# Reordering low parts, paddings, lists and copies in a routed-expert and attention kernel on one core

## The chip, the cores and the metric

The kernel runs on 1 core of one Trainium2 chip. The metric is the device time of one execution in microseconds (us); of several executions the median is given.

## What is computed

x has the shape (8, 512, 128), float32. Four blocks follow one another, each on a layer norm of x and added to x:

```python
x = x + attn_a(layernorm(x))   # linear attention: 16 heads of 8, softmax over k^T v (8x8 a head), w_out, + its input
x = x + ffn(layernorm(x))      # 8 experts (128 -> 512 -> 128, gelu), the 2 best of each token, + input, layer norm
x = x + attn_b(layernorm(x))   # causal softmax attention: 16 heads of 8, 512 positions
x = x + ffn(layernorm(x))      # the same experts again
```

In `attn_b`, `attn = softmax(where(causal, q k^T / sqrt(8), -max))`, `out = attn v`, then the output projection. In `ffn`, the router's two largest logits are put through a softmax; each of the two experts' outputs is weighted with its share, and the token itself is added ahead of the last layer norm.

## The kernel before, in words

The program is written by hand for five engines, each with a queue of its own in a fixed order; semaphores tie the queues together. B = 8 batches of L = 512 tokens in T = 4 tiles of 128 partitions. It has five stages.

**Stage A: linear attention and routing** (`A_STEPS`, i = 0 to 11, one step a batch, several batches in flight). In step i VectorE finishes batch i-2 (`x1_sum`, statistics of the next layer norm), norms batch i (`norm("la")`), takes the logits of batch i-3 (`router_1`), the maxima for the softmax of batch i-1 (`ktv_max`), and so on to `slots(i - 3)`. TensorE turns the normed rows of batch i (`turn`, L1379), then multiplies by the weights (`kv_q`, L1387 and L1392), which needs `xnT`: ScalarE's copy `xn_ready` of the turned rows, with the layer norm's scale and bias. ScalarE's order in a step is `ratios(i - 3)`, `softmax_exp(i - 1)`, `xn_ready(i)`, `residual(i)`, `h_copy(i - 2)`, `lin_copy(i - 1)`, `q_bias(i)`. GpSimd raises variances to the power -1/2 (`rstd`, L370) and scatters the rows of a batch to its experts' places in HBM (`scatter`, L380): eight indirect DMAs a batch. All ScalarE operations go through one helper and are recorded at L701.

**Expert stages** (`experts(0)` behind stage A, `experts(1)` behind stage B). The scattered rows lie in 39 tiles (NT) of 256 rows (TS), each of one expert. Per tile: SP loads the rows (`load_tile`, five tiles ahead, NX = 5), ScalarE's queue loads the weights, TensorE turns the rows (L1465), multiplies up (L1474, 8 products), ScalarE applies gelu, TensorE multiplies down (L1483, 16 products), VectorE adds the bias and multiplies by the row's share (L1106, L1112) and works out where the rows go (`dests`, L1091 to L1100), GpSimd scatters them back (`y_scatter`, L389, six buffers). In iterations 2 to 9 GpSimd also adds the last norm's bias to x (`bias_x`, L399), in 4 to 7 of `experts(1)` it scatters the last batch, one tile of 128 tokens each. Which expert and which rows a tile has comes from a table that VectorE works out and TensorE's products with 0/1 matrices spread. In the second expert stage an early list, made from the first seven batches, serves the first 21 tiles (N1 = 21), and the full table the rest. Each expert's region must end in padding rows: `pad_ends` issues eight DMAs on SP's queue, one an expert, each behind a register load from the table. SP's queue for `experts(1)` (`first` is NT, tiles count from NT):

```python
for n in range(first + NX, first + NT):
    if n == NT + 9:
        pad_ends(1)
    if n == NT + N1:
        sp.wait_ge(S["table"], at("table", 1, PER["table"]))
        wait(sp, "scattered1", B, 0)
        sp.wait_ge(S["padded"], at("padded", 1, 16 * E))
        sp.wait_ge(S["spare_filled1"], 16)
    load_tile(n)
```

**Stage B: softmax attention** (`B_STEPS`, s = 0 to 137, one step a head, 128 heads; b, r = divmod(s, 16)). TensorE computes the scores of head s twice: once with queries as rows (`logits`, L1543), from which VectorE takes the row maxima (`maxima`, L1223, four operations of up to 512 columns and a read of the accumulator), and six steps later with keys as rows (`pairs`, L1555 and L1559), after the maxima of four heads were turned (`spread_maxima`, `turn(spread)`, L1379) and subtracted from the stacked queries (`max_into_q`, L1242, written `q_stack`). ScalarE takes the exponentials of `pairs`, and TensorE multiplies by the values (`values`, L1570). The stacked keys and queries are held as a high part and a low part: ScalarE copies the projection out of PSUM rounded (`k_hi`, `q_hi`), VectorE subtracts that from the projection (`low_part`, L1211), SP stores both to HBM and loads them laid out for the heads. For batch b+1 this happens within the heads of batch b: its norm's turn at r = 9, the k product at r = 10, q at r = 12, v at r = 14, all through PSUM bank 5 (`TURN`) save v. The same bank serves `turn(spread)` at every r = 1 modulo 4, `rank` at r = 3 (read by `slots`, r = 4, L973 to L982) and the router's logits. A product into the bank waits for the reader of what it held, in the order in which TensorE issues them (`free`). Besides, VectorE has in each batch `x3_sum(b - 1)` at r = 12 (behind the output projection, L1587, r = 11), and the combination and norms of the expert stage before. In a step VectorE's order is `max_into_q`, `x3_sum`, `maxima`, `spread_maxima`, then the rest, with `low_part` at r = 11 (k) and r = 12 (q), and `slots` at r = 4. The early list's `early_tiles` stands at s = 133 and `early_lists` at s = 136, with `counts` at 132 and `tile_list` at 135 on TensorE.

**Last stage.** For each batch SP loads the two shared-out rows of each token, VectorE adds them (`last_combine`, L1183), takes statistics (`last_stats`), GpSimd the power (`rstd("z")`, L370), VectorE the negative of mean times that (`last_shift`, L1194, 128x4), ScalarE norms (`last_norm`), GpSimd multiplies and adds (`last_affine`, L429, L433), SP stores. VectorE's order is combine(i), shift(i-1), stats(i); GpSimd's is power(b), affine(b-1).

## Time and profile before

| | us |
|---|---|
| median of 3 runs | 1007.96 (1007.59 to 1008.05) |
| the profiled execution | 1004.67 |
| its span | 1002.9 |
| TensorE busy | 800.0 (80%) |
| VectorE busy | 661.3 (66%) |
| ScalarE busy | 425.4 (42%) |
| GpSimd busy | 414.9 (41%) |
| mean granted clock of TensorE, of full speed | 0.905 |
| stage A, first expert stage | 0 to 174, to 325 |
| stage B, second expert stage, last stage | to 787, to 952, to 1003 |

PE is TensorE, PEld its weight loads, DVE VectorE, ACT ScalarE, POOL GpSimd, SP SyncE; SPq and ACTq are the queues that issue DMAs. A row of a timeline has the start, the duration (both us), the engine, the line, the operation, what it writes and reads, how many were merged, and in square brackets the idle time of the engine ahead of it with what ended it. Matmul spans include the pipeline, so that neighbours overlap by some tenths of a us.

### The profile page before, as it was taken

How to read it: one execution, taken by the hardware profiler on the slowest of the kernel's cores; microseconds unless marked ns; L12 is line 12 of the kernel's file. 1: busy time of each engine (PE TensorE's matmuls, PEld its weight loads, DVE VectorE, ACT ScalarE, POOL GpSimd, SP SyncE). 2: the span in 40 equal slices, each digit the busy share in tenths (PEclk: the TensorE clock that was granted, in tenths of full speed). 3: DMA queues.
4: the chain of work that ended last, by engine and by line, in shares of the span. 5: the costliest groups of instructions: out<-in, count | busy, mean ns of one | idle time of the engine just before them, and what ended most of it. 6: DMA issues, size and time to landing. Idle time of an engine off the chain costs nothing.

```text
span 1002.9 us, 19265 instructions
## 1 busy us (share of the span) xinstructions
PE 800.0 (80%) x5477; PEld 623.3 (62%) x5477; DVE 661.3 (66%) x3039; ACT 425.4 (42%) x910; POOL 414.9 (41%) x420
## 2 busy tenths in 40 slices
PE   2666740999999699899989899898998678999900
PEld 2444530999999456665656566565665567999800
DVE  3677661484564778888788979797875363444466
ACT  1332310444344155555555555555555333344313
POOL 7547675385564201004040321314032276555556
PEclk9868755899999599999999999999999898999955
DMA  2311115577775522212323231312210565777453
GB/s 66 106 39 44 38 44 174 183 227 238 245 233 195 168 85 84 75 54 95 96 80 99 61 122 43 122 47 88 65 44 14 178 207 173 234 239 232 144 163 99
DMA packets 80776, 123.96 MB, mean 124 GB/s; under 512 B 12384, under 2 KB 51296, under 8 KB 80672
## 3 DMA queue, kind: packets, MB, share of 16 engines
q1 hardware_dynamic: 60352, 57.66, 18.7%
q10 hardware_dynamic: 11232, 46.17, 14.7%
q0 software_dynamic: 9088, 18.89, 5.4%
q8 instruction: 46, 0.75, 0.3%
q14 instruction: 58, 0.48, 0.2%
HBM read 84.83 MB, written 37.85 MB: 122 GB/s over the span
## 4 chain that ended last, share of the span: by engine, by line
PE 64%; DVE 18%; issue 8%; POOL 3%; DMA 3%; ACT 2%; SPq 1%; ACTq 0%; DVEq 0%; POOLq 0%
PE bank L1474 14%; PE bank L1483 13%; PE bank L1570 7%; PE bank L1543 7%; PE bank L1555 6%; DVE masked L1223 4%; PE bank L1379 3%; PE bank L1387 3%; PE bank L1559 2%; PE bank L1465 2%; POOL xg L380 2%; DVE l_st L870 2%; PE bank L1420 1%; ACT arena L701 1%; DVE z_st L870 1%
## 5 line engine op out<-in xcount | busy, mean ns | idle before, releaser
L1223 DVE CUSTOM_DVE_ANT_0 masked<-bank,mask 128x512 bf16<-128x512 f32 (+3 forms) x512 | 223.0, 487 | 63.8 <-PE bank L1543 62.7
L701 ACT ACTIVATE arena<-bank 128x512 f32<-128x512 f32 (+1 forms) x392 | 200.5, 528 | 137.0 <-PE bank L1559 122.5
L701 ACT ACTIVATE scratch<-bank,arena 128x256 f32<-128x256 f32 x312 | 123.5, 474 | 171.3 <-PE bank L1474 164.6
L1543 PE MATMUL bank<-k_alone,q_stack 128*128 128x512 f32 (+3 forms) x512 | 175.5, 388 | 9.9 <-DMA k_alone<-k_rows 5.1
L1555 PE MATMUL bank<-q_stack,k_alone 128*128 128x512 f32 (+3 forms) x512 | 157.8, 350 | 4.6 <-ACT arena L701 2.5
L380 POOL DMA_INDIRECT xg<-H,slot x128 | 124.4, 972 | 89.4 <-DVE slot L982 54.3
L1483 PEld LDWEIGHTS bank<-arena,scratch 128*128 128x128 f32 x1248 | 151.6, 192 | 4.1
L1474 PE MATMUL bank<-arena 128*128 128x256 f32 x624 | 153.5, 390 | 0.0
L1483 PE MATMUL bank<-arena,scratch 128*128 128x128 f32 x1248 | 151.8, 275 | 0.0
L389 POOL DMA_INDIRECT yg<-arena,dest x104 | 100.4, 966 | 92.0 <-DVE row_share L1100 71.3
L1474 PEld LDWEIGHTS bank<-arena 128*128 128x128 f32 x624 | 116.4, 197 | 13.7 <-issue 0.2
L1543 PEld LDWEIGHTS bank<-k_alone,q_stack 128*128 128x128 f32 x512 | 94.5, 205 | 20.5 <-DVE hmax L1223 9.3
L1555 PEld LDWEIGHTS bank<-q_stack,k_alone 128*128 128x128 f32 x512 | 88.4, 193 | 29.7 <-issue 25.2
L370 POOL TENSOR_TENSOR z_rs<-z_ve,minus_half 128x4 f32<-128x4 f32 x16 | 18.9, 1180 | 205.7 <-DVE z_ve L876 205.2
L1559 PE MATMUL bank<-later,ident_b 128*128 128x128 bf16 (+1 forms) x384 | 96.4, 251 | 0.0
L1106 DVE TENSOR_TENSOR arena<-bank,arena 128x256 f32<-128x256 f32 x52 | 22.0, 424 | 84.8 <-PE bank L1483 84.7
L1570 PE MATMUL bank<-arena,V 128*32 128x512 f32 (+3 forms) x1024 | 75.5, 435 | 0.6 <-ACT arena L701 0.6
L389 POOL DMA_INDIRECT yg<-z,dest x52 | 50.1, 963 | 56.1 <-DVE row_share L1100 45.8
L701 ACT ACTIVATE scratch<-bank 128x512 f32<-128x512 f32 x55 | 32.3, 597 | 91.6 <-PE bank L1570 59.3
L1465 PE MATMUL bank<-ident,arena 128*128 128x128 f32 x156 | 31.8, 287 | 40.2 <-DMA arena<-xg 38.5
L1559 PEld LDWEIGHTS bank<-later,ident_b 128*128 128x128 bf16 x384 | 37.4, 97 | 41.7 <-issue 27.2
L370 POOL TENSOR_TENSOR l_rs<-l_ve,minus_half 128x4 f32<-128x4 f32 x24 | 25.0, 1044 | 89.1 <-DVE l_ve L876 89.0
(213 smaller groups left out, 1098.6 us busy)
## 6 DMA issues: line engine op xcount, KB each, us to landing
arena<-in_experts ACTq DMA_DIRECT2D x78, 578.0 KB, 3.9
arena<-xg SPq DMA_DIRECT2D x78, 132.0 KB, 3.1
q_stack<-q_rows SPq DMA_DIRECT2D x32, 256.0 KB, 2.6
k_alone<-k_rows SPq DMA_DIRECT2D x128, 64.0 KB, 2.5
yl<-yg SPq DMA_DIRECT2D x24, 256.0 KB, 3.6
k_rows<-parts SPq DMA_DIRECT2D x24, 256.0 KB, 2.4
q_rows<-parts SPq DMA_DIRECT2D x24, 256.0 KB, 2.2
xg<-pad_rows SPq DMA_DIRECT2D x16, 132.0 KB, 2.8
```

The costliest lines, as they stand in the source:

```text
L370: nc.gpsimd.tensor_tensor(rs[:, n % 2, 0:c], ve[:, 0:c], minus_half[:, 0:c], ALU.pow).then_inc(S[k + "_rstd"], 1)
L380: nc.gpsimd.indirect_dma_start(xgs[n // B][:, :], bass.IndirectOffsetOnAxis(slot[:, n % 2, t, c:c + 1], 0), H[:, b, t, :], None,).then_inc ...
L389: nc.gpsimd.indirect_dma_start(yg[:, :], bass.IndirectOffsetOnAxis(dest[k][:, c:c + 1], 0), y_[k][:, c, :], None,).then_inc(S[f"y_scattere ...
L701: return nc.scalar.activation(out_, in_, fn, **kw).then_inc(S[name], 1)
L1223: nc.vector.tensor_tensor_reduce(out=masked[:, done[0] % 2, 0:m], in0=src[:, c:c + m], in1=mask[:, L - m:L], scale=1.0, scalar=NEG, op0=AL ...
L1465: ins = nc.tensor.transpose(bank[4][:, c * P:(c + 1) * P], xs[k][:, c, 0:P], ident[:, :])
L1474: nc.tensor.matmul(bank[f][:, 0:TS], w_cur[k][:, f * P:(f + 1) * P], xT[n % 2], start=True, stop=True).then_inc(S["up"], 1)
L1483: ins = nc.tensor.matmul(bank[6 + n % 2][:, c * P:(c + 1) * P], g_[n % 2][:, f, c * P:(c + 1) * P], w_cur[k][:, F + f * P:F + (f + 1) * P] ...
L1543: ins = nc.tensor.matmul(ASK[u][:, c0:c0 + (qt + 1) * P], q_stack[:, n % RK, qt * P:(qt + 1) * P], k_alone[:, n % RK, h % 4, 0:(qt + 1) * ...
L1555: nc.tensor.matmul(to[:, c0:c0 + L - kt * P], k_alone[:, n % RK, h % 4, kt * P:(kt + 1) * P], q_stack[:, n % RK, kt * P:L], start=kt == kt ...
L1559: nc.tensor.matmul(tri, ident_b[:, :], later[:, None, :].to_broadcast([P, len(kts), P]), start=False, stop=True, skip_group_check=True).th ...
L1570: ins = nc.tensor.matmul(PV[j * HS:(j + 1) * HS, kt * P:L], V[:, b % 2, kt, 4 * g + j, :], probs(4 * n + j, a, a + L - kt * P), start=kt = ...
```

## The change

ScalarE copies the turned rows (`xn_ready`) ahead of the ratio and the exponential in stage A. In stage B the two low parts and the slots stand ahead of the head's maxima on VectorE, and the q product and its copy move from r = 12 to r = 11. The early list moves from s = 133 and 136 to 132 and 133, its product on TensorE from 135 to 133. `pad_ends(1)` moves from the load of tile 9 to that of tile 17. The last norm's shift becomes two products of tensors, with a tile of -1 that is filled once, in the place of one `scalar_tensor_tensor`; ScalarE waits for the second.

```diff
--- before.py
+++ after.py
@@ -188,6 +188,7 @@
         topi = sb("topi", [P, T, E], U32)
         topf = sb("topf", [P, T, 2])
         gap, ratio, one_more = sb("gap", [P, T]), sb("ratio", [P, T]), sb("one_more", [P, T])
+        less_rs, minus_one = sb("less_rs", [P, T]), sb("minus_one", [P, T])
         less_mean = sb("less_mean", [P, 2, T])
         chosen = sb("chosen", [P, T, 2, E])
         picks = sb("picks", [P, 2, T, E], BF16)
@@ -280,7 +281,7 @@
         sem("table", 15)
         sem("early", 15)
         sem("listed", 1)
-        sem("table_const", 6)
+        sem("table_const", 7)
 
         sem("xs_turned", 1)
         sem("xT_copied", 1)
@@ -297,7 +298,7 @@
         for k in range(NL):
             sem(f"last_loaded{k}", 32)
         sem("last_combined", 2)
-        sem("last_shift", 1)
+        sem("last_shift", 2)
         sem("last_normed", T)
         sem("last_affine", 2)
         sem("end_affine", 2)
@@ -578,7 +579,7 @@
                 for k in range(NX):
                     load_tile(first + k)
                 for n in range(first + NX, first + NT):
-                    if n == NT + 9:
+                    if n == NT + N1 - 4:
                         pad_ends(1)
                     if n == NT + N1:
                         sp.wait_ge(S["table"], at("table", 1, PER["table"]))
@@ -807,7 +808,7 @@
 
             def last_norm(b):
                 rs = ln["z"][3]
-                ac.wait_ge(S["last_shift"], at("last_shift", b, 1))
+                ac.wait_ge(S["last_shift"], at("last_shift", b, 2))
                 for t in range(T):
                     act(z_last[b][:, t, :], z_last[b][:, t, :], ACT.Identity, "last_normed",
                         scale=rs[:, b % 2, t:t + 1], bias=less_mean[:, b % 2, t:t + 1])
@@ -821,12 +822,13 @@
             for k in ("g", "b", "bq"):
                 ac.wait_ge(S["ld_" + k], 16)
             for i in A_STEPS:
+                if i < B:
+                    xn_ready(i)
                 if 0 <= i - 3 < B:
                     ratios(i - 3)
                 if 0 <= i - 1 < B:
                     softmax_exp(i - 1)
                 if i < B:
-                    xn_ready(i)
                     residual(i)
                 if 0 <= i - 2 < B:
                     h_copy(i - 2, bank[7])
@@ -844,7 +846,7 @@
                         misc_copy(hT2[:, :], TURN, "t2_turned", "t2_copied", b + 1, ("v_mm", b, 1))
                     if r == 10:
                         misc_copy(k_hi, TURN, "k_mm", "k_hi", b + 1, ("kq_stored", b, 16 * 6))
-                    if r == 12:
+                    if r == 11:
                         misc_copy(q_hi, TURN, "q_mm", "q_hi", b + 1, ("kq_stored", b, 16 * 6))
                     if r == 14:
                         v_copy(b + 1, BACK)
@@ -1078,7 +1080,8 @@
                 nc.vector.tensor_scalar(b_mat[:, :], b_col[:, 0:1].to_broadcast([P, P]), float(SPARE), None, ALU.add
                                         ).then_inc(S["table_const"], 1)
                 nc.vector.memset(moved[:, :], 0.0).then_inc(S["table_const"], 1)
-                ve.wait_ge(S["table_const"], 6)
+                nc.vector.memset(minus_one[:, :], -1.0).then_inc(S["table_const"], 1)
+                ve.wait_ge(S["table_const"], 7)
 
             def turn_copy(n):
                 ve.wait_ge(S["xs_turned"], at("xs_turned", n, 1))
@@ -1191,9 +1194,10 @@
                 _, mv, _, rs = ln["z"]
                 ve.wait_ge(S["z_rstd"], at("z_rstd", B + b, 1))
                 wait(ve, "last_normed", b - 2, T)
-                nc.vector.scalar_tensor_tensor(out=less_mean[:, b % 2, :], in0=mv[:, b % 2, :, 0], scalar=-1.0,
-                                               in1=rs[:, b % 2, 0:T], op0=ALU.mult, op1=ALU.mult
-                                               ).then_inc(S["last_shift"], 1)
+                nc.vector.tensor_tensor(less_rs[:, :], rs[:, b % 2, 0:T], minus_one[:, :], ALU.mult).then_inc(S["last_shift"], 1)
+                ve.wait_ge(S["last_shift"], at("last_shift", b, 1))
+                nc.vector.tensor_tensor(less_mean[:, b % 2, :], mv[:, b % 2, :, 0], less_rs[:, :], ALU.mult
+                                        ).then_inc(S["last_shift"], 1)
 
             def last_half(k):
                 b, ts = B - 1, slice(k * T // 2, (k + 1) * T // 2)
@@ -1312,6 +1316,13 @@
                 n = (s - 5) // 4
                 if s % 4 == 1 and 0 <= n < B * NG:
                     max_into_q(n)
+
+                if r == 11 and 0 <= b + 1 < B:
+                    low_part(k_lo, TURN, k_hi, "k", b + 1)
+                if r == 12 and 0 <= b + 1 < B:
+                    low_part(q_lo, TURN, q_hi, "q", b + 1)
+                if r == 4 and 0 <= b - 2 < B:
+                    slots(B + b - 2, TURN)
                 if r == 12 and 0 <= b - 1 < B:
                     x3_sum(b - 1)
                 if 0 <= s < NHEADS:
@@ -1331,10 +1342,6 @@
                     if r == 8:
                         wait(ve, "t2_turned", b, 1)
                         norm("l2", nrm2, X[:, b + 1, :, :], b + 1)
-                    if r == 11:
-                        low_part(k_lo, TURN, k_hi, "k", b + 1)
-                    if r == 12:
-                        low_part(q_lo, TURN, q_hi, "q", b + 1)
                 n = (s - LAG - 7) // 4
                 if (s - LAG - 7) % 4 == 0 and 0 <= n < B * NG:
                     normalize(n)
@@ -1346,11 +1353,9 @@
                         router_1(B + b - 2, TURN)
                     if r == 2:
                         router_2(B + b - 2)
-                    if r == 4:
-                        slots(B + b - 2, TURN)
+                if s == NHEADS + 4:
+                    early_tiles(TURN)
                 if s == NHEADS + 5:
-                    early_tiles(TURN)
-                if s == NHEADS + 8:
                     early_lists(TURN)
             x3_sum(B - 1)
             experts(1)
@@ -1632,7 +1637,7 @@
                         turn(nrm2, 5, "t2_turned", b + 1, ("t2_copied", b + 1, 1))
                     if r == 10:
                         project(wk, b + 1, 5, "k_mm", ("k_lo", b + 1, 1))
-                    if r == 12:
+                    if r == 11:
                         project(wq, b + 1, 5, "q_mm", ("q_lo", b + 1, 1))
                     if r == 14:
                         project_v(b + 1, 4)
@@ -1657,7 +1662,7 @@
                     rank(B + b - 2, 5)
                 if s == NHEADS + 4:
                     counts(1, 5)
-                if s == NHEADS + 7:
+                if s == NHEADS + 5:
                     tile_list(1, 5)
             pe.wait_ge(S["o_normed"], at("o_normed", NG * B - 1, 1))
             turn(o, 4, "o_turned", B - 1, ("o_copied", B - 1, 1))
```

## Rows read from the trace of the kernel before

**Rows 1.** Stage A: length, busy PE, PEld, DVE, ACT, POOL, clock, DMA share, GB/s.
```profile
0.00:170.00 170.00, 86.52 (x395) 64.55 (x395) 99.99 (x533) 39.00 (x89) 108.47 (x122) 0.75 0.23 73
```

**Rows 2.** Timeline of stage A: turn and copy in steps 3 and 7.
```profile
52.47 1.11 PE L1379 MATMUL bank<-ident,arena 128*128 128x128 f32 x4 [3.61 <-DVE arena L886]
54.90 0.76 ACT L701 ACTIVATE arena<-bank,cols 128x512 f32<-128x512 f32 x1
...
113.44 0.66 PE L1379 MATMUL bank<-ident,arena 128*128 128x128 f32 x4 [2.59 <-DVE arena L886]
...
115.87 0.76 ACT L701 ACTIVATE arena<-bank,cols 128x512 f32<-128x512 f32 x1
```

**Rows 3.** Timeline of GpSimd at the end of stage A.
```profile
140.50 1.04 POOL L370 TENSOR_TENSOR l_rs<-l_ve,minus_half 128x4 f32<-128x4 f32 x1 [1.05 <-DVE l_ve L876]
...
168.31 0.95 POOL L380 DMA_INDIRECT xg<-H,slot  x1 [0.30 <-issue]
```

**Rows 4.** Who waited for whom, TensorE, 325 to 765 us: total, times, longest.
```profile
PE bank L1379 <- DVE parts L1211: 11.8, 7, 2.1
PE bank L1379 <- DVE place L973: 10.7, 6, 2.1
```

**Rows 5.** Timeline of stage B, heads 11 to 13 of batch 4.
```profile
581.65 0.69 DVE L1223 CUSTOM_DVE_ANT_0 masked<-bank,mask 128x512 bf16<-128x512 f32 x1 [2.98 <-PE bank L1543]
...
583.02 1.11 PE L1587 MATMUL bank<-wo,scratch 128*128 128x128 f32 x8
...
583.76 0.68 DVE L1211 TENSOR_TENSOR parts<-bank,parts 128x512 fp32r<-128x512 f32 x1
...
585.77 1.08 PE L1528 MATMUL bank<-hT,wq 128*128 128x512 f32 x2
...
586.89 0.60 ACT L701 ACTIVATE parts<-bank 128x512 fp32r<-128x512 f32 x1 [0.53 <-PE bank L1528]
...
588.19 0.69 DVE L1211 TENSOR_TENSOR parts<-bank,parts 128x512 fp32r<-128x512 f32 x1
...
589.69 0.69 DVE L1242 TENSOR_TENSOR q_stack<-q_stack,bank 128x512 fp32r<-128x512 f32 x1 [0.81 <-PE bank L1379]
```

**Rows 6.** Timeline of stage B, heads 5 and 6 of the same batch.
```profile
561.99 0.68 DVE L1223 CUSTOM_DVE_ANT_0 masked<-bank,mask 128x512 bf16<-128x512 f32 x1
...
562.96 0.48 PE L1543 MATMUL bank<-k_alone,q_stack 128*128 128x512 f32 x1
```

**Rows 7.** Timeline of GpSimd ahead of the second expert stage.
```profile
779.25 0.96 POOL L380 DMA_INDIRECT xg<-H,slot  x1 [0.30 <-issue]
```

**Rows 8.** Timelines of SP and TensorE in the second expert stage.
```profile
820.11 8.47 SPq L549 DMA_DIRECT2D xg<-pad_rows  x8
...
831.83 0.69 PE L1465 MATMUL bank<-ident,arena 128*128 128x128 f32 x2 [11.56 <-DMA arena<-xg]
832.32 3.62 PE L1474 MATMUL bank<-arena 128*128 128x256 f32 x8
...
838.02 1.89 PE L1474 MATMUL bank<-arena 128*128 128x256 f32 x8
...
841.75 1.89 PE L1474 MATMUL bank<-arena 128*128 128x256 f32 x8
```

**Rows 9.** Timelines of VectorE and GpSimd where both work in SBUF.
```profile
203.78 1.94 DVE L1100 TENSOR_TENSOR row_share<-more,arena 128x2 f32<-128x2 f32 x1
...
204.41 1.28 POOL L399 TENSOR_TENSOR X<-X,lnb 128x512 f32<-128x512 f32 x1
...
281.83 1.33 DVE L1112 TENSOR_SCALAR arena<-arena,row_share 128x128 f32<-128x128 f32 x2
...
282.96 1.34 POOL L424 TENSOR_TENSOR X<-z,X 128x512 f32<-128x512 f32 x1
...
993.02 1.22 DVE L1194 SCALAR_TENSOR_TENSOR less_mean<-z_mv,z_rs 128x4 f32<-128x4 f32 x1 [1.13 <-POOL z_rs L370]
...
994.30 1.29 POOL L433 TENSOR_TENSOR X<-arena,X 128x512 f32<-128x512 f32 x1
```

## The prediction

> **What bounds the kernel now.** I read the windows, then the timelines where an engine waits, then who waited for whom. The program has five stages, and a different thing ends each.
>
> In the first stage (linear attention, routing), 170 us, TensorE is busy for half the time at a mean granted clock of 0.75 [rows 1]: a loop from VectorE through TensorE and ScalarE back, once a batch. In it TensorE turns the normed rows in 1.11 or 0.66 us, and the copy that gives the projections their input starts only behind the softmax's exponential [rows 2]. Behind that loop GpSimd has its own queue: after the last batch's l_rs at 140.50 it issues 22 scatters, the last at 168.31, 1.26 us apart, whose landing releases the first expert stage [rows 3]. The first expert stage runs TensorE without a gap. In softmax attention TensorE waited 11.8 us in seven waits for a low part (the longest 2.1) and 10.7 us in six for `place` [rows 4]. In the second expert stage it stands idle for 11.56 us in one piece [rows 8]. In the last stage VectorE's `less_mean`, a 4-element operation, takes 1.22 us at every batch but the first [rows 9].
>
> **ScalarE's order in stage A.** The turn of step 3 ends at 52.47 + 1.11 = 53.58 and the copy starts at 54.90; that of step 7 ends at 114.10, the copy starts at 115.87 [rows 2]. A copy that stands first starts about 0.05 behind its turn, so it gains 1.27 and 1.72. There are five such steps (3 to 7; in step 2 the softmax is over before the turn, in 8 and 9 there is no copy): 5 × 1.5 = 7.5 us. What is queued behind the copy now: the ratio and the exponential, at most a copy (0.76) later, in the steady steps less, since the maximum that the exponential needs comes later anyway. The residual, in order behind both, does not move. In step 1 the exponential does wait, and the statistics behind it, and GpSimd's fills behind these: between 0 and 0.76 us, I take 0.4. The added memset and its place in the wait on seven: 0.1. GpSimd must follow the shorter loop. A step holds eight scatters, 8 × 1.26, one power of 1.04 and one twice as wide, 13.3 us in all, against a mean step of (113.44 - 52.47) / 4 = 15.2 now and 13.7 then [rows 2, 3]: it just follows. The stage ends 22 scatters behind the last l_rs, which waits 1.05 for VectorE now and will still. So the gain passes on: **7.0 us**. Bounds: 5, if it does not catch up, and 10, if less idle time lets the clock rise earlier than it does now (0.75 as a mean [rows 1]).
>
> **Low parts ahead of maxima, q a head earlier.** A typical batch, its heads 11 to 13. VectorE idles 2.98 us before the maxima of head 11, as TensorE has the k product, the values and a turn before that head's scores; k's low part (0.68) goes into that idle, and 0.6 leaves the busy stretch behind it. The q product now stands where the output projection stood, at 583.02: with 1.08 it ends at 584.10, and its copy, 0.04 behind it, with 0.60 at 584.74. So q's low part starts at 584.8 where k's started at 583.76, 1.0 later, and in between VectorE has nothing to do: the third sum, its statistics and the maxima of head 12 are queued behind. That work took 588.19 - 583.76 - 0.6 = 3.8 us between the two low parts and still will, so VectorE is ready for `q_stack` of head 13 at 584.8 + 0.6 + 3.8 = 589.2 instead of 589.69, and the idle 0.81 there is gone, since TensorE's turn no longer waits for the low part [rows 5]. The output projection (1.11) ends 0.9 later, at 585.1, before the sum at 585.4. That is 0.5; TensorE then also waits less between heads 13 and 14. I take 0.6 for each of seven batches: **4.2 us**, between 1 (the waits only change places) and 9 (of 11.8 [rows 4]). Storing and loading the rows for the next batch starts 3 us sooner; nothing waits there.
>
> **Slots ahead of the maxima of head 4.** TensorE's waits of 2.1 us for `place` go [rows 4]. But VectorE works through this stretch without a gap, and the order of its work does not shorten it. The maxima of head 5 start at 561.99, at most 0.1 sooner without the late turn, and the first of them (0.68, and 0.08 to read it out) is there at 562.67, where TensorE began head 6 at 562.96 [rows 6]. So 0.3 in each of five batches, and 0.1 in the last, where the wait was short: **1.6 us**. The rank that the slots wait for is issued ahead of head 4's scores, so it should be there in time. Bounds 0 and 6.
>
> **The early list.** It and its product on TensorE move up two and three steps, ahead of the last values. TensorE may wait 0.2 us for it. Its readers are the first tile and weight loads, but the tile load also waits for GpSimd's scatters, the last issued at 779.25 [rows 7], whose slots come no sooner. **0**, between -0.5 and 0.5.
>
> **Padding behind the 17th tile's rows.** SP issues eight paddings in 8.47 us from 820.11, ahead of the load of tile 9, and behind VectorE's table, while tiles 9 and on wait in its queue. TensorE idles 11.56 us, then runs its first eight products in 3.62 instead of 1.89 us (as at the lower level of its clock), and 0.5 goes on the exposed turn: 13.8 us [rows 8]. Moved behind load 16, the paddings make load 17 8.47 - 3.73 = 4.7 us late (a tile takes 3.73, 838.02 to 841.75), while loads run five tiles, 18 us, ahead. Load 21 waits for them to land: 8.5 us and a transfer's 3, against four tiles. What comes next: GpSimd. For tiles 4 to 7 it has four scatters and a bias, 4 × 1.26 + 1.28 + 0.2 = 6.5 us per 3.73, and so far it caught up during the stall; it will be 11 us behind. VectorE's `dest` of a tile reuses a buffer scattered six tiles back, 15 us of room at the time of writing: just enough. I deduct 0.8: **13.0 us**, bounds 8 and 14.
>
> **Means by plain products.** This is where the change is doubtful. The operation before has 4 elements and takes 1.22 us, ending at 994.24, when GpSimd's product of z ends, 0.06 before its next product starts at 994.30. The idea must be that a plain product does not wait for GpSimd. But `row_share<-more,arena`, a plain product of two SBUF operands, 2 elements, took 1.94 us at 203.78 and ended at 205.72, with GpSimd's product at 205.69 [rows 9]. So the first product waits as the fused one did. The Trainium skill, GPSIMD Engine Reference, 1. Specifications, says that the SBUF interfaces are shared, with contention for VectorE instructions in a 2-port mode "or with two SBUF inputs". By that rule, the trace agrees, neither of the two products escapes.
>
> The second product starts 0.03 behind the first, in a gap of 0.06 before GpSimd's next product of 1.29 us. If it gets in, it costs 0.2 per batch (0.16 and the semaphore), on the loop of VectorE and GpSimd that sets the pace there: 7 × 0.2 = **1.4 us lost**. If it doesn't, 1.34. Nearest row: in a pair of `arena<-arena,row_share` that ended at 283.16, the second ran through although GpSimd's product was recorded from 282.96, and that one took 1.34 instead of 1.28 [rows 9]. So I take that it gets in. Bounds: 1.5 to 3 gained (not held at all: 0.86 at the last batch and 0.1 to 0.3 at the others, where GpSimd is busy all but 0.15 of the cycle), 9.4 lost.
>
> **Sum.** 7.0 + 4.2 + 1.6 + 0 + 13.0 - 1.4 = 24.4 us off the profiled execution's 1004.67 (span 1002.9 and 1.8 around it): 980.3. The median of the runs shown, 1007.96, is 3.3 above it; on that footing **983.5**.
>
> **Rivals.**
> - *The second product loses the race* at each of seven batches: 9.4 instead of 1.4 lost, 991.5. For: the rows that were held include a plain product; GpSimd's product ends 0.02 before VectorE's. Against: the pair at 283.16.
> - *The products are not held*: 979.5. Against it stands `row_share`.
> - *GpSimd becomes the bound* in stage A and among the tiles 8 to 14: 5 and 8 instead of 7 and 13, 990.5. For it: 13.3 of 13.7 us filled, and 11 us of backlog.
> - *Clock*: with the idle time shortened, TensorE stays at the higher level in stage A and in attention: 3 to 5 us more, 979.
> - *Slower: the low parts bare.* In heads 11 and 12 VectorE now waits for product, copy and subtraction of k and of q ahead of the maxima. If no idle time covered them, 1.08 + 0.60 + 0.69 twice, 4.7 us in each of seven batches, 33 lost; with the rest (7.0 + 13.0 - 1.4 + 1.6) 1007.96 - 20.2 + 33 = 1020.8. It decides from 20.2 / 7 = 2.9 us a batch; by the rows above it is 1.0. Against it: the 2.98 of idle at head 11.
>
> **How the numbers follow.** Forecast 0.52 (own range 978 to 988), race lost 0.23, not held 0.08, GpSimd bound 0.08, clock 0.07, bare low parts 0.02. The range to 976 leaves out part of clock and not held with long gains; to 992.5 it takes in the lost race, but not that with a shortfall elsewhere. A measurement can tell about 0.2%, 2 us; faster by more holds 0.97, within 0.01, slower 0.02.
>
> **What would show it.** The copy at 0.05 behind its turn in stage A; the last routing scatter near 161.5; waits for a low part gone, with an idle of about a us before q's low part; no idle before tile 9 and eight paddings behind load 16; `less_rs` at 1.2 us and `less_mean` at 0.16. Wrong if `less_rs` takes 0.16 or `less_mean` 1.3, if TensorE waits at tiles 10 to 21, or if the attention stage is not 4 to 8 us shorter.

## The result

The kernel after takes 976.3 us (median, 973.44 to 976.83), the kernel before 1008.0 in the same comparison; the ratio is 0.9676 (95% interval 0.9653 to 0.9699), which is 975.3 us on the footing of the runs shown. The forecast was 983.5, with a range from 976.0: the right direction, but 8 us too little, and just outside the range. The profiled execution took 976.83 (span 975.1), 27.8 less than that of before; the forecast for it was 24.4.

| us less | forecast | between the two traces |
|---|---|---|
| stage A, to the last l_rs (140.50 to 129.95) | 7.0 | 10.5 |
| first expert stage, first three tiles | 0 | 1.0 |
| attention, low parts and slots | 4.2 + 1.6 | 7.1 |
| early list | 0 | 0.0 |
| second expert stage, paddings | 13.0 | 10.8 |
| last stage, two products | -1.4 | -1.6 |
| sum | 24.4 | 27.8 |

**Stage A**, timelines of TensorE and ScalarE in step 7 and of GpSimd (start, duration; the idle time ahead in brackets):

```profile
107.55 0.66 PE L1384 MATMUL bank<-ident,arena 128*128 128x128 f32 x4 [2.59 <-DVE arena L888]
...
108.25 0.78 ACT L702 ACTIVATE arena<-bank,cols 128x512 f32<-128x512 f32 x1 [4.81 <-PE bank L1384]
...
109.08 1.99 PE L1392 MATMUL bank<-wqkv,arena 128*128 128x256 f32 x8 [0.87 <-ACT arena L702]
...
110.91 1.02 PE L1397 MATMUL bank<-arena,wqkv 128*128 128x512 f32 x2
...
118.44 1.04 POOL L371 TENSOR_TENSOR l_rs<-l_ve,minus_half 128x4 f32<-128x4 f32 x1
...
129.95 1.04 POOL L371 TENSOR_TENSOR l_rs<-l_ve,minus_half 128x4 f32<-128x4 f32 x1 [0.16 <-DVE l_ve L878]
```

The copy starts at 108.25, 0.04 behind its turn (1.77 before [rows 2]). What the forecast did not have is in the two rows of L1392 and L1397: the two projections take 1.99 and 1.02 us, where in the kernel before they took 3.78 and 1.91 in this step, as at the lower level of the clock:

```profile
116.68 3.78 PE L1387 MATMUL bank<-wqkv,arena 128*128 128x256 f32 x8 [2.59 <-ACT arena L701]
120.26 1.91 PE L1392 MATMUL bank<-arena,wqkv 128*128 128x512 f32 x2
```

And GpSimd goes from one batch to the next almost without a pause: from 75 us on its longest wait is 0.70 us, and it waits 0.16 for the last variance, where it waited 1.05 [rows 3].

**Attention**, who waited for whom (TensorE, 313 to 765 us: total, times, longest), the first line of the kernel before for comparison; and two output projections, one batch apart, before and after:

```profile
PE bank L1543 <- DVE hmax L1223: 4.1, 7, 1.8
...
PE bank L1548 <- DVE hmax L1227: 17.0, 24, 1.8
...
PE bank L1384 <- DVE q_stack L1246: 5.0, 7, 0.7
```
```profile
527.92 1.11 PE L1587 MATMUL bank<-wo,scratch 128*128 128x128 f32 x8
...
583.02 1.11 PE L1587 MATMUL bank<-wo,scratch 128*128 128x128 f32 x8
...
623.94 1.05 PE L1592 MATMUL bank<-wo,scratch 128*128 128x128 f32 x8
...
677.64 1.05 PE L1592 MATMUL bank<-wo,scratch 128*128 128x128 f32 x8
```

The waits for a low part (11.8) and for `place` (10.7) of [rows 4] are gone, and those for the row maxima have grown from 4.1 to 17.0. The two of the kernel after stand 53.70 us apart, against 55.10 before. But they are the only neighbours among the first six that do: the four distances ahead of them are 54.97 to 55.25. The same wait at head 6 of batch 5 and of batch 6 shows why:

```profile
601.85 0.79 PE L1548 MATMUL bank<-k_alone,q_stack 128*128 128x512 f32 x1 [1.59 <-DVE hmax L1227]
...
656.81 0.50 PE L1548 MATMUL bank<-k_alone,q_stack 128*128 128x512 f32 x1 [1.58 <-DVE hmax L1227]
```

Behind the first the granted clock is at half for some 3 us (the product takes 0.79 instead of 0.50), behind the second it is not. It fell in four batches of this execution and in two of the profiled execution of before.

**Second expert stage.** TensorE turns the rows of a tile ahead of the products of the tile before, so the stall at the turn of tile 9 [rows 8] held up the products of tile 8. It is gone, and two smaller ones stand in its place. Here are VectorE and GpSimd, then TensorE, at the turn of tile 9; and VectorE and TensorE at the turn of tile 16 (the texts recorded ahead of the runs count both by the products, as tiles 8 and 15):

```profile
798.07 1.93 DVE L1094 TENSOR_SCALAR late<-arena,of_e 128x2 f32<-128x2 f32 x1
...
798.68 1.28 POOL L400 TENSOR_TENSOR X<-X,lnb 128x512 f32<-128x512 f32 x1
...
802.60 0.41 PE L1470 MATMUL bank<-ident,arena 128*128 128x128 f32 x2 [1.26 <-DVE arena L1089]
...
829.98 0.16 DVE L1100 TENSOR_TENSOR dest<-late,arena 128x2 uint32<-128x2 f32 x1 [3.41 <-DMA yg<-arena,dest]
...
830.77 0.41 PE L1470 MATMUL bank<-ident,arena 128*128 128x128 f32 x2 [1.77 <-DVE arena L1089]
```

VectorE waits 3.4 us for the landing of a scatter six tiles back: GpSimd's backlog, which the stall used to absorb.

**Last stage**, the last batch:

```profile
965.19 1.22 DVE L1197 TENSOR_TENSOR less_rs<-z_rs,minus_one 128x4 f32<-128x4 f32 x1 [1.13 <-POOL z_rs L371]
...
966.45 0.16 DVE L1199 TENSOR_TENSOR less_mean<-z_mv,less_rs 128x4 f32<-128x4 f32 x1
966.47 1.27 POOL L434 TENSOR_TENSOR X<-arena,X 128x512 f32<-128x512 f32 x1
```

The first product takes 1.22 us as the fused one did [rows 9], the second runs in the gap ahead of GpSimd's next. A batch takes 4.32 us instead of 4.12.

### The profile page after: what moved, and what is told of

The parts are those of the page before. It is cut to its first block, busy times and chain, and to the rows that moved or that the text cites. A ratio compares the mean times of both kernels' runs of the same rounds, so it can differ in the third digit from the quotient of the medians.

```text
span 975.1 us, 19274 instructions
## 1 busy us (share of the span) xinstructions
PE 795.9 (82%) x5477; PEld 620.2 (64%) x5477; DVE 661.6 (68%) x3048; ACT 423.6 (43%) x910; POOL 415.0 (43%) x420
## 4 chain that ended last, share of the span: by engine, by line
PE 64%; DVE 18%; issue 8%; POOL 3%; DMA 3%; ACT 2%; SPq 1%; ACTq 0%; DVEq 0%; POOLq 0%
PE bank L1479 13%; PE bank L1488 13%; PE bank L1575 7%; PE bank L1548 7%; PE bank L1560 6%; DVE masked L1227 4%; PE bank L1384 3%; PE bank L1392 3%; PE bank L1564 2%; POOL xg L381 2%; PE bank L1470 2%; DVE l_st L872 2%; PE bank L1425 2%; PE bank L1533 1%; ACT arena L702 1%
## 5 line engine op out<-in xcount | busy, mean ns | idle before, releaser
L1479 PE MATMUL bank<-arena 128*128 128x256 f32 x624 | 150.5, 385 | 0.0
L1575 PE MATMUL bank<-arena,V 128*32 128x512 f32 (+3 forms) x1024 | 78.0, 446 | 0.0
L1575 PEld LDWEIGHTS bank<-arena,V 128*32 128x32 f32 x1024 | 30.3, 111 | 46.7 <-issue 38.9
```

Source lines behind the costliest of these rows:

```text
L1479: nc.tensor.matmul(bank[f][:, 0:TS], w_cur[k][:, f * P:(f + 1) * P], xT[n % 2], start=True, stop=True).then_inc(S["up"], 1)
L1575: ins = nc.tensor.matmul(PV[j * HS:(j + 1) * HS, kt * P:L], V[:, b % 2, kt, 4 * g + j, :], probs(4 * n + j, a, a + L - kt * P), start=kt = ...
```

## The experiments

In the first four one part of the change is made alone in the kernel before.

**The copy first (e1_copy_first).**

```diff
+                if i < B:
+                    xn_ready(i)
                 if 0 <= i - 3 < B:
                     ratios(i - 3)
                 if 0 <= i - 1 < B:
                     softmax_exp(i - 1)
                 if i < B:
-                    xn_ready(i)
                     residual(i)
```

> The kernel before with only the copy of the turned rows moved ahead of the ratio and the exponential. If this edit alone made stage A 10.5 us shorter (7.6 by copies that start sooner, 2.7 because the projections of step 7 then ran at the higher level of the clock, 3.0 instead of 5.7 us) and 1.0 more at tiles 1 and 2, the first tile's turn stands at 163.3 and the stage of experts ends 11.5 sooner; total 11 to 13 us less. If the prediction's sum held and the rest came from elsewhere (the other edits of the same program), it is 7 us less.

Measured: 993.43 us, ratio 0.9854 (0.9827 to 0.9882). The first tile's turn stands at 163.37, the last l_rs at 129.90. All of stage A's gain is this edit. Over steps 3 to 7 the projections took 22.2 us in this run, 22.9 in the kernel after, and 26.4 to 26.9 in the four programs whose stage A is the old one (sums of the durations of both): by these durations the clock gave 3.9 us in the kernel after, with 26.7 in the profile of before, and 4.5 here. It gave them in different steps: the two projections took 3.01 us together in step 7 there, in step 6 here, and 4.49 in step 7 here. What decides in which step the level rises stays open.

**The low parts (e2_low_parts).**

```diff
+                if r == 11 and 0 <= b + 1 < B:
+                    low_part(k_lo, TURN, k_hi, "k", b + 1)
+                if r == 12 and 0 <= b + 1 < B:
+                    low_part(q_lo, TURN, q_hi, "q", b + 1)
                 if r == 12 and 0 <= b - 1 < B:
                     x3_sum(b - 1)
...
-                    if r == 12:
+                    if r == 11:
                         project(wq, b + 1, 5, "q_mm", ("q_lo", b + 1, 1))
```

> The kernel before with only the low parts ahead of the maxima and the q product a head earlier. If the aligned traces read right, a batch loses 0.9 us between the k product and the v product (15.90 to 15.02), 7 times: 6.2 us, plus or minus 1.3 us for every place where the granted clock falls to half or no longer does. The prediction had 0.6 a batch, 4.2. The slower rival (bare low parts) would add time.

Measured: 997.35 us, ratio 0.991 (0.9875 to 0.9944).

```profile
633.56 1.05 PE L1587 MATMUL bank<-wo,scratch 128*128 128x128 f32 x8
...
687.76 1.05 PE L1587 MATMUL bank<-wo,scratch 128*128 128x128 f32 x8
```

A batch takes 54.20 to 54.26 where the clock stays up: 0.86 less, and the attention stage from its first to its last output projection 6.1 less than in the profile of before. The median is 10 us lower, more than that. The fourth experiment gives a likely reason.

**The slots (e3_slots).**

```diff
+                if r == 4 and 0 <= b - 2 < B:
+                    slots(B + b - 2, TURN)
                 if r == 12 and 0 <= b - 1 < B:
                     x3_sum(b - 1)
...
-                    if r == 4:
-                        slots(B + b - 2, TURN)
```

> The kernel before with only the slots ahead of the maxima of head 4. By the aligned traces 0.5 us in each of six batches, 3 us; the wait of 2.1 for place turns into one of 1.6 for the row maxima at head 6. If that one wait in one piece is what lets the granted clock fall behind it (it fell in four batches of the kernel after, in two of before), the clock falls here in three or more batches, at 1.3 us each, and the total is 3 us less to 3 us more. If the low parts' edit is what makes the clock fall, it falls in e2 and not here.

Measured: 1003.86 us, ratio 0.9962 (0.9949 to 0.9976). A batch takes 54.6 where the clock stays up, 0.5 less. It fell three times, in two batches: at 476 and 534 us behind q's low part (the old wait), at 506 behind head 6. In the run before this one it fell twice, both times behind the wait for `place`. So both kinds of wait can be followed by a fall.

**The paddings (e4_pads).**

```diff
-                    if n == NT + 9:
+                    if n == NT + N1 - 4:
                         pad_ends(1)
```

> The kernel before with only the paddings moved from tile 9 to tile 17. The stall of 11.56 us ahead of tile 8 goes, with it 1.7 of slow products and 0.5 of the turn; but GpSimd's backlog comes to the surface: 1.4 at tile 8 (VectorE held) and 1.9 us at tile 15 (the buffer of dest is scattered too late). 10.4 us less if so, with a wait of VectorE for a landing near tile 15; 13.0 if the prediction's 0.8 for GpSimd was right.

Measured: 997.04 us, ratio 0.9892 (0.9865 to 0.9919). From the first to the last tile 144.8 us, 10.8 less than before, with both small stalls (1.28 and 1.67 us of TensorE). This run says something else as well. Its attention stage is, instruction for instruction, that of the kernel before, and took 3.7 us longer, since the clock fell five times and not twice. The windows in which it did (length, busy PE, PEld, DVE, ACT, POOL, clock, DMA share, GB/s):

```profile
478.00:480.00 2.00, 1.43 (x6) 1.00 (x6) 0.98 (x2) 0.00 (x0) 0.00 (x0) 0.71 0.83 304
506.00:508.00 2.00, 1.39 (x6) 1.25 (x6) 1.31 (x9) 0.00 (x0) 1.01 (x1) 0.54 0.00 0
564.00:566.00 2.00, 2.00 (x11) 1.81 (x10) 1.99 (x8) 1.08 (x2) 0.00 (x0) 0.54 0.00 0
620.00:622.00 2.00, 2.00 (x9) 1.38 (x9) 1.61 (x4) 0.60 (x1) 0.00 (x0) 0.50 0.00 0
678.00:680.00 2.00, 2.00 (x9) 1.43 (x8) 1.96 (x12) 1.20 (x3) 0.17 (x1) 0.50 0.14 47
```

The first stands behind the wait for q's low part, the other four behind the wait for `place`; a fall costs 0.9 to 1.5 us. The other two traces with this attention stage (e1_copy_first, e11_warm_a_before) have three falls each. So the profiled execution of before, with two, was a favourable one, and its 1004.67 stood 3.3 below the median. The twelve executions of the kernel before in this comparison agree as far as they can: the one with a mean clock of 0.905 took 1004.66 us, the three with 0.900 took 1009.21 to 1010.04. Where in those the clock was low isn't known. The single gains of the four runs (14.3, 10.4, 3.9, 10.7) add up to 39 us, less 1.4 for the products, where the change brought 31.7 between the medians: that the four edits share the cost of the falls fits the traces, but was not tested by itself.

The next four start from the kernel after.

**The fused shift back (e6_fused_shift).** 

```diff
-                nc.vector.tensor_tensor(less_rs[:, :], rs[:, b % 2, 0:T], minus_one[:, :], ALU.mult).then_inc(S["last_shift"], 1)
-                ve.wait_ge(S["last_shift"], at("last_shift", b, 1))
-                nc.vector.tensor_tensor(less_mean[:, b % 2, :], mv[:, b % 2, :, 0], less_rs[:, :], ALU.mult
-                                        ).then_inc(S["last_shift"], 1)
+                nc.vector.scalar_tensor_tensor(out=less_mean[:, b % 2, :], in0=mv[:, b % 2, :, 0], scalar=-1.0,
+                                               in1=rs[:, b % 2, 0:T], op0=ALU.mult, op1=ALU.mult
+                                               ).then_inc(S["last_shift"], 1)
```

> The kernel after with the fused scalar_tensor_tensor back in the place of the two products. If the second product costs 0.2 us in each batch of the last stage (4.32 us a batch after, 4.12 before), the affines of GpSimd stand 4.12 us apart again and the time is 1.4 us less. If the products had been a gain or cost nothing, it is the same or more.

Measured: 974.5 us, ratio 0.9664 (0.9638 to 0.9689). The medians are 1.8 apart, which their intervals can't separate; the rows do it: GpSimd's products stand 4.12 and 4.13 us apart again, where they stood 4.32 apart.

```profile
956.51 1.26 POOL L434 TENSOR_TENSOR X<-arena,X 128x512 f32<-128x512 f32 x1
...
960.64 1.28 POOL L434 TENSOR_TENSOR X<-arena,X 128x512 f32<-128x512 f32 x1
```

**GpSimd's bias later (e7_bias_later).**

```diff
-                    if 2 <= n < 2 + B:
-                        bias_x(layer * B + n - 2)
+                    lag = 10 if layer else 2
+                    if lag <= n < lag + B:
+                        bias_x(layer * B + n - lag)
```

> The kernel after with GpSimd's eight additions of the last norm's bias in tiles 10 to 17 of the second expert stage instead of 2 to 9, away from the four tiles in which it also scatters the last batch. If GpSimd's backlog is what still costs time there, the wait of VectorE for a landing ahead of dest (3.4 us, 1.8 of TensorE) at tile 15 and the 1.3 of TensorE at tile 8, where VectorE was held beside the addition, go: 3.2 us less. If the paddings (eight DMAs and their bytes) or the late load 17 are what costs there, nothing changes.

Measured: 972.81 us, ratio 0.966 (0.9637 to 0.9684). From the first to the last tile 142.1 us, 2.7 less. Both stalls are gone; `dest` runs without a wait:

```profile
826.71 0.16 DVE L1101 TENSOR_TENSOR dest<-late,arena 128x2 uint32<-128x2 f32 x1
```

The turn of tile 17 now comes 0.8 us late, by its load: that part is the paddings' own.

**The sums of the expert output earlier (e8_combine_early).**

```diff
-                    if r in (2, 3):
+                    if b == 0 and r in (2, 3):
                         combine(b + 1, r - 2)
+                    if r == 13 and b + 2 < B:
+                        combine(b + 2, 0)
+                        combine(b + 2, 1)
```

> The kernel after with the two sums of the expert output of batch b+1 (combine, 0.69 us each) moved from heads 2 and 3 to head 13 of the batch before, where VectorE idles for 2.0 us. If VectorE's unbroken work in heads 0 to 6 makes TensorE wait 1.6 us at head 6, the wait falls to 0.3, a batch takes 52.4 to 52.6 instead of 53.7 us, six times, and the granted clock has no wait behind which to fall there: 7 to 12 us less. If TensorE bounds those heads, and the wait only moves, less than 3 us.

Measured: 971.84 us, ratio 0.9646 (0.9619 to 0.9673), 4.5 less than the kernel after by the medians: neither the 7 to 12 of the first expectation nor the less than 3 of the second, and not in the way expected. The wait at head 6 fell only from 1.6 to 1.1, and a new one of 0.8 stands before the v product, which needs VectorE's scaling behind the sums (TensorE, 455 to 720 us):

```profile
PE bank L1551 <- DVE hmax L1227: 8.5, 14, 1.1
PE bank L1542 <- DVE scratch L1257: 3.2, 4, 0.8
```

A batch takes 54.13 us, more than the 53.70 of an undisturbed one of the kernel after. But all five do, within 0.05 us: the clock did not fall once between 400 and 700 us (1.00, against 0.98 in the kernel after and 0.97 in the run of the paddings). So VectorE's work does count in heads 0 to 6 (moving 1.4 us of it took 0.5 off the wait), but since no batch got shorter, the gain of this edit is the clock's.

**Products that nobody reads, ahead of a stage (e9_warm).**

```diff
+            wait(pe, "scattered0", B // 2, 0)
+            warm(22)
             experts(0)
+            warm(11)
...
+            warm(12)
             experts(1)
```

> The kernel after with products that nobody reads (128x384) put on TensorE where it idles: 22 after the landing of the seventh batch's scatters ahead of the first expert stage, 11 ahead of attention, 12 ahead of the second expert stage. If the level of the clock at the start of a stage goes by what TensorE did just before, the first tiles of both expert stages start at the full level (1.3 us and 1.0 less) and so do the first heads of attention (clock 0.5 from 320 to 338 us in the kernel after; 3 to 6 less): 5 to 8 us less in all. If it does not, the products cost nothing or up to 3 us where they are late.

Measured: 981.52 us, ratio 0.9745 (0.9721 to 0.9769): 5.2 slower than the kernel after by the medians, and worse than either expectation.

```profile
150.25 16.90 PE L1532 MATMUL bank<-wqkv,ident 128*128 128x384 f32 x44 [10.82 <-DMA xg<-H,slot]
166.98 0.38 PE L1470 MATMUL bank<-ident,arena 128*128 128x128 f32 x2
...
168.29 1.89 PE L1479 MATMUL bank<-arena 128*128 128x256 f32 x8
```

The mechanism holds: the first tile runs at the full level (0.38 and 1.89 instead of 0.66 and 3.45). But one such product is two instructions and takes 0.66 us at the full level, so the block ends only at 167 and the stage starts 3.6 us late. In attention the 11 gave nothing by the time: the first heads wait for VectorE's maxima, and the clock was at half again from 329 to 342 us.

**All of it, resized (e10_all).** The fused shift, the bias later, 11, 7 and 9 products instead of 22, 11 and 12, and the sums behind the third norm of head 13:

```diff
                     if r == 13:
                         norm("l3", H[:, b - 1, :, 0:D], X[:, b - 1, :, :], b - 1)
+                if r == 13 and b + 2 < B:
+                    combine(b + 2, 0)
+                    combine(b + 2, 1)
```

> The kernel after with four things put together: the fused shift (1.4 us less), the bias in tiles 10 to 17 (2.7, as the trace of that run has it), the two sums of the expert output in head 13 but behind the third norm, so that the v product no longer waits 0.8 us for the scaling of head 13 (3.4 and 0.8 in each of five batches: 7), and 11, 7 and 9 products that nobody reads ahead of the three stages, sized by 0.66 us each so that they end before the stage can start (1.8 and 1.5). Together 13.4: 963 us. If the earlier single gains share a cause (one place where the clock falls), it stays above 967.

Measured: 961.85 us, ratio 0.9536 (0.9518 to 0.9554), where 963 was expected. A batch takes 53.10 to 53.15 us in all five, with no fall.

```profile
153.66 9.71 PE L1535 MATMUL bank<-wqkv,ident 128*128 128x384 f32 x22 [11.20 <-DMA xg<-H,slot]
163.29 0.44 PE L1473 MATMUL bank<-ident,arena 128*128 128x128 f32 x2
...
164.70 1.89 PE L1482 MATMUL bank<-arena 128*128 128x256 f32 x8
```

**Stage A: the clock alone (e11_warm_a_before).** In the kernel before:

```diff
+                if 2 < i < B:
+                    pe.wait_ge(S["xn_ready"], at("xn_ready", i - 1, 1))
+                    for _ in range(2):
+                        nc.tensor.matmul(bank[0][:, 0:2 * P], ident[:, :], wqkv[:, 0:2 * P], start=True, stop=True)
                 if i < B:
                     pe.wait_ge(S["la_normed"], at("la_normed", i, T))
...
+                if 2 < i < B:
+                    pe.wait_ge(S["q_biased"], at("q_biased", i - 1, 1))
+                    for _ in range(2):
+                        nc.tensor.matmul(bank[3][:, 0:2 * P], ident[:, :], wqkv[:, 0:2 * P], start=True, stop=True)
```

> The kernel before, its order untouched, with four products of 128x256 that nobody reads in each of the steps 3 to 7 of stage A, two ahead of the turn and two behind it, in time in which TensorE idles anyway. If the projections of those steps are on the path and 4 to 5 of the 11 us that the copies' move brought came by the level of the clock, then holding the level up without the move brings 4 us or more (the projections 3.0 instead of 5.3 a step), down to a mean step of 13.3 us where GpSimd binds. If the path runs elsewhere and the clock is a bystander, the time does not fall, or grows by up to 2.6 us a step where the products are late.

Measured: 993.44 us, ratio 0.9873 (0.9836 to 0.9911), the same as with the copy's move (993.43), and with ScalarE's old order. The last l_rs starts at 128.19.

```profile
94.30 1.99 PE L1387 MATMUL bank<-wqkv,arena 128*128 128x256 f32 x8 [1.69 <-ACT arena L701]
96.13 1.02 PE L1392 MATMUL bank<-arena,wqkv 128*128 128x512 f32 x2
...
104.14 0.66 PE L1379 MATMUL bank<-ident,arena 128*128 128x128 f32 x4 [1.88 <-DVE arena L886]
...
107.35 1.99 PE L1387 MATMUL bank<-wqkv,arena 128*128 128x256 f32 x8 [1.69 <-ACT arena L701]
```

TensorE still waits 1.69 for the late copy, and yet a step takes 13.05 us (94.30 to 107.35) where it took 15.2. Both remedies, an earlier copy and faster projections, end at the same place: GpSimd's queue with next to no pause. The copy's move with the clock held low was not run.

**Both, in the best kernel (e12_all_warm_a).** The kernel above all of it, with the first of the two edits just shown (two products ahead of the turn in steps 3 to 7).

> The kernel e10_all with two products of 128x256 that nobody reads ahead of the turn in steps 3 to 7 of stage A. A step takes 13.0 us there on average. If GpSimd's queue (13.3 us by my sum, eight scatters and three powers) is what bounds a step now, the time is that of e10_all within 1 us, though the projections run at the full level; if the loop through TensorE still does, up to 1.5 us a step, 6 us, less.

Measured: 958.91 us, ratio 0.9519 (0.9499 to 0.9538), the fastest here, 49 us below the kernel before. Against the run without them it is 2.9 us less by the medians, and the last l_rs stands at 127.30 instead of 130.03. But 1.5 of these 2.7 us are there before an added product can count. The turn of step 3, which waits for VectorE, and the last l_rs, without the added products and with them:

```profile
53.91 1.11 PE L1387 MATMUL bank<-ident,arena 128*128 128x128 f32 x4 [3.63 <-DVE arena L889]
...
130.03 1.06 POOL L371 TENSOR_TENSOR l_rs<-l_ve,minus_half 128x4 f32<-128x4 f32 x1
```
```profile
52.40 0.65 PE L1387 MATMUL bank<-ident,arena 128*128 128x128 f32 x4 [2.77 <-DVE arena L889]
...
127.30 1.04 POOL L371 TENSOR_TENSOR l_rs<-l_ve,minus_half 128x4 f32<-128x4 f32 x1
```

From the one to the other it is 76.12 against 74.90 us: 1.2 less, about what was expected of a queue of GpSimd that is full already. The two products did not keep the level up either: the projections of one step in five ran at the full level (1.99 us for the first of them, 3.16 to 3.56 in the others). GpSimd is without a pause from 78 us on.

## Why the prediction was right or wrong

**Stage A** is the step that failed: "So the gain passes on: 7.0 us". The stage gave 10.5. The direct gain was right (1.26 to 1.72 a copy, 7.3 in five copies), but the sum took the projections at the speed they had before. They took 3.9 us less over the five steps, 4.5 in the run of the copy alone, and the run with ScalarE's old order and added products showed that faster projections alone shorten the stage as much. The clock was a rival, with 3 to 5 us and a chance of 0.07. [rows 1] had the low mean of 0.75, and [rows 8] eight products of 128x256 at 3.62 and at 1.89 us; from them the price of a step's projections at the lower level (5.7 against 3.0 us) could have been estimated. The loss ahead of step 3 was 1.2 us (its turn stands at 53.64, 52.47 before), forecast 0.5. GpSimd's 13.3 us was right in kind and some 0.3 too high: with the added products of e11_warm_a_before the steps took 12.94 to 13.08. In the kernel after they took 13.5 in the mean, 13.7 by the forecast, with two pauses of GpSimd left from 67 us on (1.02 and 0.70): it all but became the bound, as one rival had it, but at more gain, not less.

**First expert stage.** 1.0 us more, unforeseen: tile 1's eight products already run at the full level (1.89 instead of 2.54 us). Why the level rose sooner is not shown.

**Low parts.** 0.86 a batch, forecast 0.6; **slots** 0.5, forecast 0.3. That the traces show 7.1 and not the 9 of these two terms fits the two falls of the clock more that the kernel after had. Both mechanisms held: the idle time of about a us ahead of q's low part, and a wait for the maxima in the place of that for `place`. The bare low parts did not come.

**The footing.** The second step that failed. "On that footing 983.5" took the 3.3 us between the profiled execution of before and its median as a constant that goes with the kernel. The profiled execution of after stood 0.5 above its median. Of the 8.2 us between 983.5 and 975.3, the terms are 3.4, this footing 3.3, and 1.5 is what the result lies below the profiled execution of the kernel after. What the 3.3 was is argued, not shown: the traces point to the count of falls of the clock in attention, two in the profiled execution, three and five in others of the same stage. The change took one of the two places where they happen.

**Paddings.** 10.8, forecast 13.0, inside the bounds. The term for GpSimd's backlog, 0.8, was the one mis-sized: 1.3 at the turn of tile 9 and 1.9 at that of tile 16, where the forecast called a wait of TensorE at tiles 10 to 21 a sign of being wrong. The first came by a row that was not counted, a 128x2 operation of VectorE that took 1.93 us beside the bias's addition.

**Early list.** From the last output projection to the first tile 7.24 us, 7.22 before.

**Products.** As forecast: held, 1.22, then 0.16, and 0.2 us a batch lost. The Trainium skill, GPSIMD Engine Reference, 1. Specifications, names VectorE's instructions with two SBUF inputs among those that contend with GpSimd. The trace agrees: seven of the eight first products took 1.22 us beside a product of GpSimd, the one without such a product beside it took 0.16. The second product has two SBUF inputs too, and took 0.16 each time, in the gap between two of GpSimd's.

## What to carry to other kernels

When an idle time of TensorE inside a loop gets shorter, price the loop's matmuls at both levels of the clock, from rows of the same operation: the change of level brought some 4 us here beside 7 by the wait itself. Compare batch by batch between fixed points, and count where the clock fell, before a profiled execution is taken for the median. Before a stall is removed, add up what every other queue did during it: GpSimd's work came back as some 3 us of the 13.8.

## What the runs showed of the hardware

In attention TensorE's granted clock fell to half for 2 to 4 us behind single waits of 1.6 to 2.1 us, in a stage where it was busy for 282 of 300 us (400 to 700 us, kernel after); behind the same wait it fell in some batches and not in others (601.85 and 656.81 above), and not behind the wait of 1.1 us at head 6 (e8_combine_early, e10_all and e12_all_warm_a, five batches each). Why it fell in one batch and not in the next stays open. Products without a reader (0.5 us each, 128x256), placed in idle time, went with the full level in all five steps where four stood in a step (e11_warm_a_before), and in one of five where two did (e12_all_warm_a). They cost nothing to be seen where they ended before the work that they stood ahead of (e10_all), and 3.6 us where they did not (e9_warm).
